# Another order for the lists of tiles 0, 1 and 2 on four engines of a fused retention and FFN kernel

### What is the reference?

```python
def reference(x, W_Q, W_K, W_V, W_G, W_O, gn_w, gn_b, w_gate, w_up, w_down):
    xn = layernorm(x)                      # x: (8, 1024, 256)
    # retention, 8 heads of 32
    Q = xpos(xn @ W_Q); K = xpos(xn @ W_K, downscale=True); V = xn @ W_V
    Y = ((Q @ K.T) * D) @ V                # D[n, m] = gamma_h ** (n - m) for n >= m, else 0
    Yn = groupnorm(Y) * gn_w + gn_b        # per head
    g = xn @ W_G
    attn = (g * sigmoid(g) * Yn) @ W_O
    # FFN, 256 -> 704 -> 256; q() rounds blocks of 16 to FP4 (E2M1) and scales back
    h = silu(q(xn) @ q(w_gate).T) * (q(xn) @ q(w_up).T)
    return x + attn + q(h) @ q(w_down).T
```

### What does the change do?

The same calls are made, on the same engines and tiles, with the same shapes. Their order is changed in `start`, `first_step` and `second_step` of TensorE, VectorE, ScalarE and GpSimd; `step` and `finish` are as they were. The added waits on semaphores hold for one tile or one part each and stand at the end of the diff. The diff is cut to its core.

```diff
@@ GpSimd @@
                 first_rstd(0, slice(0, 1))
+                x_divide(0)
+                divide(0)
                 x_size(0)
-                divide(0)
+                size(0)
                 first_rstd(1, slice(1, TILES_FIRST))
-                size(0)
-                x_divide(0)
                 size(1)
                 divide(1)
                 rescale(0)
                 divide(2)
+                rescale(1)
                 x_low_part(0)
-                rescale(1)
...
@@ GpSimd, second_step @@
-                h_divide(1)
-                rope_sum(2)
-                x_size(3)
                 x_divide(3)
+                rope_sum(2)
+                gate_gain(1)
                 variance(1)
                 root(1)
                 shift(4)
+                x_size(3)
                 y_gains(1)
+                z_sum(1)
                 x_low_part(4)
-                z_sum(1)
                 gate_gain(2)
...
@@ VectorE @@
                 largest(0)
+                x_reciprocal(0)
                 reciprocal(0)
-                x_reciprocal(0)
+                x_inverse(0)
                 inverse(0)
-                x_inverse(0)
                 first_stats(1)
                 first_stats(2)
+                x_difference(0)
+                x_to_grid(0)
                 largest(1)
                 reciprocal(1)
                 difference(0)
                 inverse(1)
-                x_largest(1)
                 to_grid(0)
                 largest(2)
+                x_rescale(0)
                 reciprocal(2)
...
@@ ScalarE @@
                 normalise(0)
+                x_magnitude(0)
                 magnitude(0)
+                qkvg_high_part(0)
                 normalise(1)
-                x_magnitude(0)
-                qkvg_high_part(0)
                 average_v(0)
+                magnitude(1)
+                average_v(1)
+                qkvg_high_part(1)
                 centre_v(0)
-                magnitude(1)
-                qkvg_high_part(1)
+                xq_high_part(0)
                 high_part(0)
-                average_v(1)
-                xq_high_part(0)
+                high_part(1)
+                centre_v(1)
+                magnitude(2)
+                low_part(0)
                 x_high_part(0)
-                centre_v(1)
-                low_part(0)
-                high_part(1)
-                magnitude(2)
+                qkvg_low_part(0)
                 low_part(1)
+                qkvg_low_part(1)
                 qkvg_high_part(2)
...
@@ ScalarE, end of first_step and second_step @@
                 high_part(9)
-                h_again(0)
+                normalise(3)
+                xq_high_part(2)
                 low_part(9)
-                xq_high_part(2)
+
+            def second_step():
+
+                copy_y(1)
                 clear_low_half()
                 h_high_part0(0, b_hT, hT_hi)
-
-            def second_step():
-
-                normalise(3)
                 h_high_part1(0, b_hT, hT_hi)
+                h_magnitude(1)
                 z_high_part(0)
-                copy_y(1)
-                h_magnitude(1)
...
@@ TensorE, start @@
                 keep_awake(6)
-                turn(0)
-                turn(1)
                 turn_x(0)
                 qkvg_rest_of(0)
                 keep_awake(3)
+                turn(0)
+                turn(1)
+                qkvg_rest_of(1)
                 turn_rest(0)
-                qkvg_rest_of(1)
+                turn_rest(1)
                 centre_qkvg(2)
-                turn_rest(1)
                 centre_qkvg(3)
                 turn(2)
                 turn(3)
+                project_qk(0)
                 qkvg_rest_of(2)
-                project_qk(0)
                 turn_rest(2)
+                turn(4)
                 qkvg_rest_of(3)
                 turn_rest(3)
-                turn(4)
                 turn(5)
@@ TensorE, first_step @@
                 turn_x(1)
+                turn(6)
                 score(0)
-                turn(6)
                 project_qk(1)
                 attend(0)
                 outer(0)
                 turn_rest(6)
                 gate_up(0, 1, gu_c_ready)
+                turn_y(0)
+                gate_up(1, 1, gu_b_ready)
                 turn(7)
-                gate_up(1, 1, gu_b_ready)
-                turn_y(0)
                 gate_up(2, 1, gu_a_ready)
+                turn_rest(7)
                 turn_qk(1)
-                turn_rest(7)
@@ TensorE, second_step @@
                 turn_x(2)
+                attend(1)
+                turn_h(0)
+                outer(1)
+                gate_up(0, 2, gu_c_ready)
                 turn_z(0)
-                turn_h(0)
-                attend(1)
-                outer(1)
                 down_first(0)
-                gate_up(0, 2, gu_c_ready)
+                gate_up(1, 2, gu_b_ready)
                 turn_y(1)
-                gate_up(1, 2, gu_b_ready)
                 gate_up(2, 2, gu_a_ready)
                 turn_qk(2)
                 project_vg(2)
                 down_middle(0)
                 down_last(0)
+                project_out_high(0)
                 score(2)
-                project_out_high(0)
@@ the added waits @@
             def gate_and_values(t):
 
                 act.wait_ge(vg_ready, t + 1)
+                if t == 2:
+                    act.wait_ge(gate_scaled, t)
...
                 if n in (1, 2):
                     act.wait_ge(w_rounded[n - 1], 2)
+                if n == 3:
+                    act.wait_ge(w_low, 4)
...
                 if t >= 2 and n == 1:
                     pe.wait_ge(hT_low1, t - 1)
+                if t == 2 and n == 1:
+                    pe.wait_ge(hT_low2, 1)
...
                 if m == 8:
                     pe.wait_ge(kv_add, 1)
+                    pe.wait_ge(h_quant, 1)
```

More of the change, by code:

```diff
@@ L649, in start @@
                 divide(2)
+                rescale(1)
                 x_low_part(0)
-                rescale(1)
-                x_divide(1)
+                x_size(1)
                 size(2)
                 rescale(2)
+                x_divide(1)
                 divide(3)
-                x_size(1)
+                x_low_part(1)
+                rope_sum(0)
                 size(3)
-                rope_sum(0)
-                divide(4)
-                x_low_part(1)
+                x_low_part(2)
             def first_step():
                 rescale(3)
+                x_size(2)
+                divide(4)
+                h_divide(0)
+                gate_gain(0)
+                x_divide(2)
+                rope_sum(1)
                 size(4)
[L666 to L669, removed]
+                variance(0)
                 rescale(4)
-                variance(0)
-                x_divide(2)
                 root(0)
-                x_size(2)
+                shift(3)
                 y_gains(0)
+                z_sum(0)
+                h_divide(1)
+                out_low_parts()
                 x_low_part(3)
-                shift(3)
-                z_sum(0)
-                out_low_parts()
+            def second_step():
+                x_divide(3)
+                rope_sum(2)
                 gate_gain(1)
-            def second_step():
-                h_divide(1)
-                rope_sum(2)
-                x_size(3)
-                x_divide(3)
                 variance(1)
@@ L973, in start, with first_step @@
                 inverse(1)
-                x_largest(1)
                 to_grid(0)
                 largest(2)
+                x_rescale(0)
                 reciprocal(2)
-                x_difference(0)
-                x_reciprocal(1)
-                x_to_grid(0)
                 inverse(2)
-                x_rescale(0)
                 difference(1)
                 to_grid(1)
-                x_inverse(1)
-                largest(3)
+                x_largest(1)
                 xq_low_part(0)
+                x_reciprocal(1)
                 difference(2)
                 to_grid(2)
+                largest(3)
                 reciprocal(3)
+                x_inverse(1)
+                inverse(3)
                 rope_sines(0)
[L992 to L996, removed]
                 rope_cosines(0)
                 largest(4)
+                high_part(5)
                 reciprocal(4)
+                qkvg_low_part(3)
+                difference(3)
+                x_difference(1)
+                x_to_grid(1)
+                to_grid(3)
+            def first_step():
                 x_rescale(1)
                 inverse(4)
-            def first_step():
-                difference(3)
                 x_largest(2)
-                to_grid(3)
                 h_products(0)
-                x_reciprocal(2)
                 h_largest(0)
                 h_reciprocal(0)
+                x_reciprocal(2)
+                h_inverse(0)
                 mask_last(0)
```

(109 more changed lines are left out.)

### What does the profiler show before the change?

The page is one execution under the profiler, slowest core; times in us unless marked ns, Lnnn a source line. Parts: engine busy times, 40 slices in busy tenths (PEclk is TensorE's granted clock), DMA queues, the critical chain, the costliest instruction groups (busy, mean ns, idle before and its releaser), DMA issues.

```text
span 139.3 us, 3069 instructions; the slowest of 8 cores (138.8 to 139.3 us)
## 1 busy us (share of the span) xinstructions
PE 130.2 (93%) x1163; PEld 110.6 (79%) x1163; DVE 120.0 (86%) x258; ACT 78.3 (56%) x200; POOL 94.5 (68%) x113
## 2 busy tenths in 40 slices
PE   0999989999999999999999999999999999998791
PEld 0997569787788878889888988888888888886691
DVE  0399997899989969998998899889898988999971
ACT  4213899968568585828455755556353706256230
POOL 1568997779969986964975797389737754676500
PEclk9999999999999999999999999999999999999999
DMA  4999999994000000001000100010010001001001
GB/s 131 193 278 322 289 342 265 355 314 172 2 5 2 0 0 5 0 0 42 0 0 0 42 0 0 8 37 0 0 41 4 0 0 42 0 0 42 1 20 55
DMA packets 6030, 10.48 MB, mean 75 GB/s; under 512 B 640, under 2 KB 4352, under 8 KB 5888
## 3 DMA queue, kind: packets, MB, share of 16 engines
q1 hardware_dynamic: 5872, 10.23, 24.3%
q10 hardware_dynamic: 144, 0.07, 0.2%
HBM read 9.24 MB, written 1.05 MB: 74 GB/s over the span
## 4 chain that ended last, share of the span: by engine, by line
PE 74%; DVE 8%; POOL 6%; ACT 4%; issue 2%; DMA 2%; DVEq 0%
PE banks L1503 12%; PE banks L1505 12%; PE banks L1504 12%; PE banks L1509 6%; PE banks L1510 4%; PE banks L1594 4%; PE banks L1727 3%; PE banks L1611 2%; POOL raw L551 2%; PE banks L1579 2%; DMA ident<-const_ident_dram 2%; PE banks L1682 2%; PE banks L1738 2%; PE banks L1648 1%; PE banks L1653 1%
## 5 line engine op out<-in xcount | busy, mean ns | idle before, releaser
L1503 PE MATMUL banks<-w_gu_hi,xqT_hi 128*128 128x512 f32 (+1 forms) x48 | 18.9, 393 | 0.3 <-ACT yT L1253 0.3
L1505 PE MATMUL banks<-w_gu_hi,xqT_lo 128*128 128x512 f32 (+1 forms) x48 | 18.0, 375 | 0.0
L1504 PE MATMUL banks<-w_gu_lo,xqT_hi 128*128 128x512 f32 (+1 forms) x48 | 17.9, 372 | 0.0
L606 POOL TENSOR_TENSOR h_quot<-h,h_inv 128x704 f32<-128x704 f32 x7 | 9.8, 1393 | 11.8 <-DVE h_inv L881 11.7
L593 POOL TENSOR_TENSOR qk<-qk_cos,qk_sin 128x512 f32<-128x512 f32 x8 | 10.9, 1368 | 5.1 <-DVE qk_cos L853 5.1
L1503 PE MATMUL banks<-w_qkvg_hi,xT_hi 128*128 128x512 f32 x32 | 13.3, 415 | 0.0
L618 POOL TENSOR_TENSOR rstd<-var_eps,power 128x9 f32<-128x9 f32 x7 | 12.8, 1826 | 0.5
L1505 PE MATMUL banks<-w_qkvg_hi,xT_lo 128*128 128x512 f32 x32 | 12.6, 394 | 0.0
L1504 PE MATMUL banks<-w_qkvg_lo,xT_hi 128*128 128x512 f32 x32 | 12.5, 391 | 0.0
L1515 PE MATMUL banks<-ident 128*128 128x128 f32 x50 | 8.6, 357 | 3.7 <-DMA ident<-const_ident_dram 3.7
L1509 PE MATMUL banks<-w_dn_both,hT_hi 128*128 128x256 f32 x42 | 11.5, 297 | 0.0
(11 more groups left out here) (174 smaller groups left out, 412.4 us busy)
## 6 DMA issues: line engine op xcount, KB each, us to landing
waves<-const_waves_dram SPq DMA_DIRECT2D x1, 2304.0 KB, 15.0
x_in<-in_x_dram SPq DMA_DIRECT2D x8, 128.0 KB, 7.4
raw<-in_w_gu_dram SPq DMA_DIRECT2D x2, 512.0 KB, 7.8
xT_in<-in_xT_dram SPq DMA_DIRECT2D x8, 128.0 KB, 8.9
out_dram<-y_out SPq DMA_DIRECT2D x8, 128.0 KB, 2.1
waves<-const_waves_dram SPq DMA_DIRECT2D x2, 384.0 KB, 9.1
raw<-in_w_down_dram SPq DMA_DIRECT2D x2, 352.0 KB, 9.4
w_qkg<-in_w_qkg_dram SPq DMA_DIRECT2D x1, 512.0 KB, 8.2
```

The lines of the kernel that those rows point to most:

```text
L606: pool.tensor_tensor(blocks(h_quot[:]), blocks(h[:]), spread(h_inv[:]), ALU.mult).then_inc(h_divided, 1)
L1503: pe.matmul(out, hi[:, k], w_hi[:, k], start=start, stop=False)
L1504: pe.matmul(out, hi[:, k], w_lo[:, k], start=False, stop=False)
L1505: return pe.matmul(out, lo[:, k], w_hi[:, k], start=False, stop=stop)
```

### How fast was the old version?

| what | before |
|---|---|
| time, median of 3 runs (lowest, highest) | 141.26 us (141.1, 141.31) |
| span of the profiled execution, slowest core (all 8) | 139.3 us (138.8 to 139.3) |
| PE, DVE, POOL, ACT busy over the span | 93%, 86%, 68%, 56% |
| granted TensorE clock, both dies | 1.000 |
| PE busy in 0 to 19.3, 19.3 to 62, 62 to 139.3 us | 14.79, 42.37, 73.01 us |
| DVE busy in the same stretches | 13.40, 38.62, 67.96 us |
| longest PE waits | 3.7 us (DMA of ident, at the start), 0.9, 0.5, 0.5, 0.3, 0.3 us |

### What happened to the run time?

Run time went up by 0.62%.

| what | before | after |
|---|---|---|
| median (lowest, highest), measured together | 141.28 us (141.1, 141.43), 4 runs | 142.12 us (141.93, 142.34), 4 runs |
| ratio to before, 95% interval | 1 | 1.0062 (1.005 to 1.0073) |
| profiled execution: slowest core's span | 139.3 us | 140.2 us, in a run of 142.0 us |
| PE, DVE, POOL, ACT busy | 130.2, 120.0, 94.5, 78.3 us | 129.6, 122.9, 94.5, 78.7 us |
| granted TensorE clock, both dies | 1.000 | 1.000 |

The change made the kernel slower by 0.84 us. PE did the same 1163 instructions; DVE was busy 2.9 us longer with the same 258. PE's busy time is not a measure of its work here: the row of score(0) takes 1.40 us before and 0.75 after, because the last of its head groups waits in the kernel's code for ScalarE's copy of V, which ended at 33.70 us before, when score(0) had begun at 33.05.

A forecast was written before the change was run, and what follows sets the result against it. TensorE was taken as the bound (busy 42.37 of 42.7 us from 19.3 to 62 us); +0.1 - 0.26 + 0.1 us and some tenths gained at tile 3 made about -0.2 us, so 141.05 us, range 140.1 to 142.0 us.

The forecast's parts named there:

- the wait of attend(0): TensorE at attend(0) of tile 0: masks about 0.6 us later may cost it 0.1 us.
- The start: TensorE up to gate_up(0) of tile 0: rescale(0) still ends near 16.7 us, arrival changes by 0 to +0.1 us.
- turn(6) ahead of score(0): TensorE's new order in tile 0: masks about 0.6 us later, may cost attend(0) 0.1 us.
- second_step: ScalarE: normalise(3) no longer before copy_y(1), attend(1) earlier; the 0.26 us wait before gate_up goes.
- Tile 3: VectorE and ScalarE arrive ahead of their deadlines at tile 3: some tenths of a us gained.
- The other side: ScalarE in the start: low_part(1) and qkvg_low_part(1) 0.7 us later than thought, delaying turn(2) and project_qk(0); 141.9 us.

### Why was the prediction wrong?

It forecast 141.05 us (-0.2 us) and the kernel took 142.12 us, 0.84 us more than before. The range ended at 142.0. The step that failed is the wait of attend(0), the product of the masked scores with V for tile 0. The sum put it at 0.1 us, from turn(6) alone, and had no term for VectorE's own calls ahead of the masks. It measured 0.86 us, and one VectorE call made most of it: with that call moved, 0.27 us was left.

**The main cause.** In the new order VectorE's inverse(4), one tensor_scalar on 128x44 elements (it turns reciprocals of block maxima into scales), begins 0.17 us after GpSimd's rescale(3), a tensor_tensor of 1.50 us, and is held until that ends: 1.38 us instead of 0.17. VectorE's calls run in order, so h_products(0), which score(0) needs, began at 33.21 instead of 32.07 us, and the masks (the scores times the decay mask, which attend(0) reads) came later still. TensorE waited 0.35 us before score(0) and 0.86 us before attend(0), and from there on it was 1.0 to 1.2 us late in the trace. With this one call made 1.6 us earlier, where GpSimd is idle, the changed kernel took 141.18 us, 0.94 us less. With rescale(3) moved behind divide(4) instead and turn(6) behind score(0), inverse(4) took 0.18 us in the very place of its list where it had taken 1.38, and the kernel 141.68 us. With only rescale(3) and inverse(4) brought together in the kernel before, that took 142.01 instead of 141.28 us.

The Trainium skill, "SBUF — State Buffer", section "Who interferes with whom", says that VectorE's second pair of SBUF ports is also GpSimd's only one, that a tensor_scalar can run in a mode that takes both pairs, and that whoever starts first keeps the shared pair for a whole instruction while the other is fully blocked. The traces agree on the hold: in the six of them, 23 calls of tensor_scalar from SBUF to SBUF took over 0.22 us, and each ended 0.02 to 0.06 us after a GpSimd tensor_tensor that had begun before it (16.71 and 16.67, 32.97 and 32.92, 34.01 and 33.97, 35.26 and 35.22 us, for four), whatever was left of that when they began.

**The start.** The prediction said that rescale(0) on GpSimd would still end near 16.7 us since the same calls stood ahead of it. It ended at 17.15 instead of 16.67. x_size(0), 0.30 us, had been done at 6.81 us while GpSimd was idle, and in the new list it stands behind divide(0), where GpSimd has no idle time left; and x_divide(0) began at 8.49 where divide(0) had begun at 8.37. centre_qkvg(3) came at 21.26 instead of 20.87 us. But at gate_up(0) of tile 0 TensorE was 0.16 us late where 0 to 0.1 was forecast: a small miss. Behind it the two turn_rest calls took 0.86 instead of 0.62 us, which makes the 0.39 us at turn_qk(0). Yet the whole changed kernel with inverse(4) moved, which is almost as late there (31.18 us), was no slower than before, so the start lists are not the loss. How much they cost by themselves was not run.

**turn(6) ahead of score(0).** Forecast: masks 0.6 us later, 0.1 us of wait before attend(0). mask_last(0) began at 36.06 instead of 34.57 us and the wait was 0.86 us, but turn(6) was not what did it: with turn(6) put back alone the kernel took 142.07 us, because score(0) then waited for h_products(0). The term itself was small, if larger than forecast, where nothing else was late: with inverse(4) moved, the masks came 0.75 us later than before and attend(0) waited 0.27 us. What the sum lacked was VectorE's time between x_rescale(1) and the masks. The prediction took durations of calls from the trace before as if they went with the call; a duration of 0.17 us beside an idle GpSimd doesn't hold beside a busy one, and the trace before had the warning, inverse(2) with 1.08 us.

**second_step.** On ScalarE, normalise(3) no longer ahead of copy_y(1) was to take away the wait of 0.26 us before gate_up(0) of tile 2. The wait went: none stands before 51.42 us. Yet from attend(0) to turn_qk(2) TensorE took 19.10 us after and 19.00 before, so it wasn't won. With inverse(4) moved the stretch took 18.82 us (36.66 to 55.48), 0.18 us less than before. That VectorE, still behind, ate the gain fits this; it was not tested apart.

**Tile 3.** The sum took another some tenths off for VectorE and ScalarE arriving early at tile 3, without a row behind them. Its other terms give -0.06 us. From turn_qk(2) to turn_qk(3) TensorE took 13.22 us after, with inverse(4) held or moved, and 13.16 before: no run shows this gain. That the kernel with inverse(4) moved took 141.18 us, near the 141.05 forecast, therefore doesn't bear the sum out.

**The other side.** The way to a slower kernel that was named, low_part(1) and qkvg_low_part(1) 0.7 us late on ScalarE, did not happen. turn(2) was 0.47 us late (22.65 against 22.18 us), but it followed centre_qkvg(3) without a wait, so those two did not hold it. project_qk(0), which now stands one call earlier in the list, began at 23.44 us against 23.29, and by gate_up(0) TensorE had all but 0.16 us back.

### What carries over to other kernels?

When lists of VectorE and GpSimd are put in another order, set the two new lists beside each other in time and look for a short tensor_scalar or a two-input SBUF operation that falls just behind the start of a long GpSimd instruction; price it with what is left of that instruction (here up to 1.2 us for a call of 0.17), and ask whether VectorE has that slack. A row whose duration is several times that of its group is worth a look in the profile before, even where it costs nothing there; it counts as busy time, so no list of waits names it. Put such calls into GpSimd's idle gaps: one moved call was worth 0.94 us of 142.

### What did the runs show of the hardware?

The hold depends on the kind of VectorE operation. In the run with inverse(4) moved, a reciprocal and a reduction of the same tile ran under GpSimd's divide(4) (33.31 to 34.69 us) at the durations that they have elsewhere (0.43 and 0.89 us), as the timeline of DVE shows; only the tensor_scalar behind them was longer than its usual 0.18 to 0.20 us:

```profile
32.99 0.89 DVE L871 TENSOR_REDUCE h_max<-h 128x44 f32<-128x704 f32 x1
33.91 0.43 DVE L876 RECIPROCAL h_rec<-h_max 128x44 f32<-128x44 f32 x1
34.26 0.20 DVE L820 RECIPROCAL x_rec<-x_max 128x16 f32<-128x16 f32 x1
34.38 0.37 DVE L881 TENSOR_SCALAR h_inv<-h_rec 128x44 f32<-128x44 f32 x1
```

Where the result goes matters as well. h_size, a tensor_scalar on 128x44 elements like inverse(4) but with its output in PSUM, took 0.19 us in the kernel before at 41.57 us, in the middle of GpSimd's rescale(4) (40.93 to 42.33 us), and 0.20 us in the changed kernel at 42.13 us, inside rope_sum(1) (41.85 to 43.14 us).

A VectorE call with two inputs in SBUF is held too: difference(4) took 1.62 us instead of 0.88 in the changed kernel, where it began 0.41 us after GpSimd's gate_gain(0), and 1.34 us with inverse(4) moved.

It works the other way round too. In the kernel before, VectorE's difference(4), whose two inputs both lie in SBUF, ran from 37.81 to 38.69 us, and GpSimd's rope_sum(1), begun 0.16 us later, took 1.87 us where it otherwise takes 1.29. In the kernel before with rescale(3) and inverse(4) brought together it took 1.90 us, again 0.16 us behind difference(4); and in the changed kernel x_divide(2) took 1.20 us instead of 0.62, begun 0.17 us after VectorE's to_grid(4). The first of these rows:

```profile
37.97 1.87 POOL L593 TENSOR_TENSOR qk<-qk_cos,qk_sin 128x512 f32<-128x512 f32 x1 [0.22 <-DVE qk_cos L853]
```
